# TensorE's attention blocks written out without a loop, and the row maxima sent two groups ahead of SyncE's wait for keys

**Trace summary.** One profiled execution on the slowest core, in us unless ns is written; L12 is line 12 of the kernel. 1 busy time (PEld: TensorE's weight loads), 2 busy tenths in 40 slices (PEclk: granted clock), 3 DMA queues, 4 the chain that ended last, 5 costly groups with the idle time before them and its releaser, 6 DMA issues. The chain is left out here.

```text
span 4184.0 us, 92779 instructions
## 1 busy us (share of the span) xinstructions
PE 3988.5 (95%) x30812; PEld 1975.2 (47%) x30812; DVE 3459.0 (83%) x4528; ACT 2711.0 (65%) x4969; POOL 843.8 (20%) x553
## 2 busy tenths in 40 slices
PE   9979999999999999999999999999999899999998
PEld 5633333333333333333333333333333599999998
DVE  9967888988887879788788898898889678777775
ACT  4427777877786768677677787787778533333333
POOL 6512000000000000000000000000000377877775
PEclk9968988988897979789788898898889999999999
DMA  8972023114111400331050113013201122222220
GB/s 300 342 152 68 28 44 56 33 30 64 33 33 34 65 28 28 46 54 34 27 67 27 33 41 60 27 34 57 44 27 57 59 79 80 80 80 80 79 74 33
DMA packets 315662, 273.83 MB, mean 65 GB/s; under 512 B 156593, under 2 KB 225201, under 8 KB 315314
## 3 DMA queue, kind: packets, MB, share of 16 engines
q1 hardware_dynamic: 314194, 264.36, 25.3%
q0 software_dynamic: 1120, 4.19, 0.3%
HBM read 157.30 MB, written 110.10 MB: 64 GB/s over the span
## 5 line engine op out<-in xcount | busy, mean ns | idle before, releaser
L731 DVE TENSOR_REDUCE half_max<-first_ps 128x2 f32<-128x1024 f32 x2038 | 2429.7, 1216 | 437.0 <-PE first_ps L590 430.9
L697 ACT ACTIVATE probs<-score_ps 128x512 f32<-128x512 f32 x4096 | 2225.2, 596 | 772.4 <-PE score_ps L604 673.1
L616 PE MATMUL pv_ps<-probs,v_s 128*32 128x256 f32 x16384 | 1447.9, 428 | 23.4 <-ACT o_sb L707 23.2
L604 PE MATMUL score_ps<-q_s,k_s 49*128 49x512 f32 x4096 | 1132.8, 541 | 109.2 <-issue 97.3
L604 PEld LDWEIGHTS score_ps<-q_s,k_s 49*128 49x128 f32 x4096 | 423.1, 198 | 1087.5 <-ACT probs L697 966.3
L590 PE MATMUL first_ps<-k_s,q_s 48*128 48x512 f32 x4076 | 908.1, 437 | 23.0 <-PEq L189 9.9
L616 PEld LDWEIGHTS pv_ps<-probs,v_s 128*32 128x32 f32 x16384 | 336.0, 112 | 848.8 <-issue 566.2
L846 POOL TENSOR_TENSOR num<-num,rden 128x1024 f32<-128x1024 f32 x2 | 4.7, 2370 | 2845.2 <-DMA rden<-rden_d 2845.2
L1021 ACT ACTIVATE act_f<-fc_ps,b 128x512 f32<-128x512 f32 x256 | 174.7, 683 | 449.7 <-PE fc_ps L974 447.6
L590 PEld LDWEIGHTS first_ps<-k_s,q_s 48*128 48x128 f32 x4076 | 434.4, 209 | 63.8 <-DVE half_max L731 51.8
L1098 DVE CAST a_hi<-act_f 128x512 fp32r<-128x512 f32 x256 | 268.9, 1051 | 132.6 <-ACT act_f L1021 132.4
(11 more groups left out here) (108 smaller groups left out, 2539.1 us busy)
## 6 DMA issues: line engine op xcount, KB each, us to landing
q_s<-q_hi_d SPq DMA_DIRECT2D x512, 64.0 KB, 2.1
o_d<-o_sb SPq DMA_DIRECT2D x128, 256.0 KB, 2.0
x_t<-x_c_in SPq DMA_DIRECT2D x32, 512.0 KB, 5.7
q_hi_d<-q_hi SPq DMA_DIRECT2D x32, 512.0 KB, 4.4
q_lo_d<-q_lo SPq DMA_DIRECT2D x32, 512.0 KB, 4.9
k_s<-k_hi_d SPq DMA_DIRECT2D x128, 128.0 KB, 4.2
q_s<-q_lo_d SPq DMA_DIRECT2D x256, 64.0 KB, 2.1
x_res<-x_in SPq DMA_DIRECT2D x32, 512.0 KB
```

Source lines behind the costliest of these rows:

```text
L604: pe.matmul(bank(s, u)[:, :], k_s[g][at, a, t * P:(t + 1) * P], q_s[g][at, a, :], start=True, stop=True).then_inc(scored, 1)
L616: last = pe.matmul(pv_ps[h * VC:(h + 1) * VC, queries], v_s[g][:, t, h, :], probs[s % 2][:, h, queries], start=t == 0 and part == 0, stop= ...
L697: nc.scalar.activation(probs[s % 2][:, u, :], bank(s, u)[:, :], ACT.Exp).then_inc(exped, 1)
L731: dve.reduce_max(half_max[g % 2][:, :, a * TT + t, keys], first_ps[keys][:, :, :], AX.X)\
```

**Timings so far.**

| what | value |
|---|---|
| time, median of 3 runs (lowest to highest) | 4223.25 us (4206.92 to 4233.9) |
| the profiled execution's own time, and its span | 4185.98 us, 4184.0 us |
| PE busy in the span | 3988.5 us (95%) |
| DVE busy | 3459.0 us (83%) |
| ACT busy | 2711.0 us (65%) |
| mean granted TensorE clock of the span | 0.908 |
| instruction queue q8 | 296 packets, 4.85 MB, 0.5% of the DMA engines |

**Computes.**

```python
q = x @ q_w.T + q_b
xd = conv1d(x, conv_w, stride=2, groups=C) + conv_b
k, v = xd @ k_w.T + k_b, xd @ v_w.T + v_b
att = softmax((q @ k.T) * D ** -0.5)          # per head: 2048 x 1024
x = layernorm(x + (att @ v) @ out_w.T + out_b)
h = layernorm(x) * ln_gamma + ln_beta
y = silu(h @ w1 + fc1_bias)
x = layernorm(x + 0.5 * (y @ w2 + fc2_bias))
```

**Change tried.** TensorE's 31 loop iterations become straight code, with thresholds of waits that are constants. In SyncE's program `load_max` for the group two ahead is issued at the end of a group, behind the store of its outputs; in the blocks that load keys, the wait for those keys and the load of the next queries come after it.

```diff
             def one_block(n, refill, next_kv):
                 for g in groups:
-                    if g + 1 < G:
-                        load_max(n, g + 1)
-                    elif refill:
-                        load_max(n + 1, 0)
-
-                    if refill:
-                        if next_kv is None:
-                            sp.wait_ge(scored, 4 * (STEPS * n + KT * (g + 1)))
-                        else:
-                            sp.wait_ge(pv_done, STEPS * n + KT * (g + 1) + 2)
-                            sp.wait_ge(begun, 1)
-                            load_kv(sp, e, next_kv, g)
-                            sp.wait_ge(kv_loaded[g], KVL * (next_kv + 1))
+                    if refill and next_kv is None:
+                        sp.wait_ge(scored, 4 * (STEPS * n + KT * (g + 1)))
                         sp.wait_ge(begun, 1)
                         load_q(sp, e, n + 1, g)
+                    elif refill:
+                        sp.wait_ge(pv_done, STEPS * n + KT * (g + 1) + 2)
+                        sp.wait_ge(begun, 1)
+                        load_kv(sp, e, next_kv, g)
...
                     sp.dma_start(heads, o_sb[g % 2][:, :]).then_inc(o_stored[g % 2], 16)
+                    if g + 2 < G:
+                        load_max(n, g + 2)
+                    elif refill:
+                        load_max(n + 1, g + 2 - G)
+                    if refill and next_kv is not None:
+                        sp.wait_ge(kv_loaded[g], KVL * (next_kv + 1))
+                        sp.wait_ge(begun, 1)
+                        load_q(sp, e, n + 1, g)
...
+            load_max(0, 1)
             with sp.Fori(0, B - 1) as b:
...
-            with pe.Fori(0, NB - 1) as n:
-                one_block(n, True)
-            one_block(NB - 1, False)
+            for n in range(NB):
+                one_block(n, n < NB - 1)
```

**After the run.** Faster: a run takes 9.8% less time than it did.

| what | before | after |
|---|---|---|
| time, median (lowest to highest) | 4215.09 us (4197.8 to 4233.9, 4 runs) | 3805.58 us (3794.98 to 3809.36, 4 runs) |
| span of the profiled execution | 4184.0 us | 3807.5 us |
| mean granted clock of the span | 0.908 | 0.987 |
| last weighing of values in the attention stage | 3292.50 us | 2915.37 us |

The ratio is 0.9024, with a 95% interval from 0.8977 to 0.907. The profiled executions differ by 376.5 us, and the attention stage ends 377.1 us earlier, so the gain lies in it alone. The runs also lie closer together than before: 14 us from the lowest to the highest, against 36 us.

What follows compares the result with a forecast made beforehand. The prediction took TensorE to bound the kernel in attention, busy 2752.62 of 2885 us. It summed 91.5 + 11.1 + 254 = 357 us, taking 4223 to about 3866 us, and forecast 3870 us, range 3790 to 4030 us.

Steps and rivals of the forecast that it cites:

- the pauses called "issue": TensorE in attention: 91.5 us idle in 29 pieces, those of about 3 us at the loop's back edge; written-out code removes them.
- the half clock is the larger part: TensorE in attention: time at half clock is the largest part of the gain, 254 of 357 us.
- the full clock holds without idle pieces: TensorE in attention: without idle pieces the full clock should hold, as from 3400 to 3600 us with TensorE busy throughout.
- The term that was mis-sized is the clock's: TensorE in attention: 22% of 2885 us, about 635 us, at half clock; 40% of that is 254 us.
- the earlier sending of maxima: TensorE's waits for row maxima in attention: sending them earlier removes most of 11.1 us.
- The rival by which ScalarE's and VectorE's own back edges would now hold TensorE: Their kept loops pause as long and hold TensorE; perhaps half the gain remains, near 4040 us; no chance of its own.
- The rival by which straight code stalls for instructions: TensorE's straight code stalls twice as often, at half clock: another 345 us, near 4570 us; slower by over 1%: 0.03.

**Why the prediction was right, and what it mis-sized.**

The main cause of the measured outcome is that TensorE no longer stops at the back edge of its loop. Before, it stopped at 30 of them for 97.3 us in all, and at each of them it ran at half clock, for 655.4 us in all; at 36 matmuls against 60 in 6 us, that half clock cost 0.40 x 655.4 = 262 us. Together these are 359 of the 377 us by which the attention stage became shorter in the profiled executions. At three of the 30 the half clock had begun 1.6 to 3.3 us before the stop, behind a wait for row maxima; but with the loop kept and no such wait left, all 30 pauses had their spell, so the back edge alone is enough. A loop with two blocks in its body, hence 14 pauses in place of 30, took 3979.96 us, between 4215.09 us of before and 3805.58 us of after. Pauses of 3 us put into straight code brought a spell at half clock nine times out of nine.

- The prediction said that the pauses called "issue" come from the back edge and go with it. This was right: from 280 to 2915 us none is left in after. The Trainium skill, "Runtime: NRT & Kernel Launch", section "Instruction fetch mechanics", states that a taken branch to a target outside the window of instructions at hand forces a fetch before execution goes on. The trace agrees in that straight code never stopped in this way and each back edge did, for 2.0 to 5.8 us, and in that one or two packets of the instruction queue start within 1.7 us before to 1.0 us after the start of each of the 30 pauses, with the longer pauses where there are two; that the fetch is what TensorE waits for was not isolated here.
- It said that the half clock is the larger part, and that the full clock holds without idle pieces. This was right too: the granted clock stayed at 1.00 from 330 to 2900 us. The Trainium skill, "TensorE: Matmul & The Clock Gate", section "Why this matters for your kernels", advises against idle gaps between bursts of matmuls because the clock falls back. The trace agrees: each of nine pauses of about 3 us put into straight code was followed by half clock, 279.9 us in all.
- The term that was mis-sized is the clock's: 254 us were put in for it, from a mean granted clock of 0.89 over 405 to 3290 us. In that window before had 647 us at half clock, which the rounded mean made 635; the window left out 29 us of the first back edge's spell; and after has 9 us more half clock at the start of the stage than before. So 667 us were saved, worth 267 us. The first pause, 5.79 us, was left out likewise, as the waits were read from 430 us on. This makes the sum 375 instead of 357 us, for an execution with a span of 4184.0 us. The prediction also passed over 22.4 us of short waits for ScalarE's copies of the outputs in its account of TensorE's idle time; they stayed in after (23.4 us), so it did no harm.
- The other part of the miss, 3870 us forecast against 3805.58 us measured, is that the terms came from that execution while they were taken off a median of 4223.25 us. The medians of before and after differ by 409.5 us where the profiled executions differ by 376.5 us. Slower executions of before had more half clock to lose: the mean granted clock was 0.909 in one of 4192.11 us and 0.896 in one of 4248.63 us, which is 763 and 883 us at half clock, and 0.40 x 120 = 48 us of the 56 us between them.
- The prediction gave the earlier sending of maxima 11.1 us. In the kernel with TensorE's loop it brought nothing measurable (4225.65 us against 4229.22 us of before, ratio 1.0002). In the kernel without that loop it is worth 74 us: with TensorE written out alone the time was 3879.95 us, against 3805.58 us with both. There the maxima that SyncE sends behind its wait for keys and its own back edge came up to 4.19 us late, and six such waits of TensorE brought 119.5 us at half clock. In before the longest wait for maxima was 1.48 us; that TensorE's own slowness at block ends hid the rest is likely but not shown. Counting a wait by its length in the profile of before missed this, and also that four of the ten waits there had half clock behind them.
- The rival by which ScalarE's and VectorE's own back edges would now hold TensorE did not come true. After shows one wait of 0.3 us for VectorE in the stage, and none for ScalarE's exponentials. The rival by which straight code stalls for instructions fell as well: from 280 to 2915 us the trace of after has no "issue" wait.

**What to carry to other kernels.**

Where TensorE bounds a stage, read the granted clock behind each of its idle pieces and charge the piece with the slow spell behind it: here 3.2 us of pause cost about 12 us, (97.3 + 262) / 30. Take the stage's slow time from fine windows, not from a rounded mean, and check whether a second source of idleness grows once the first is gone, as the waits for maxima did here, from 11.1 to 21.3 us. If the code can't be written out in full, fewer turns with a longer body help roughly in proportion to the back edges that go: 16 of 30 fewer brought 235 of the 409.5 us here.

**What the runs showed of the hardware that was not expected.**

- Short idle pieces were enough for the half clock, and not with certainty. Six of eight pauses of 1.52 us had a spell, and so had four waits of 1.19 to 1.48 us in before; a pause of 2.01 us at a back edge of the loop with two blocks had none. None of nine pauses of 0.67 us had one of its own, nor had eight waits of 0.17 to 0.84 us with TensorE written out alone and six of 0.60 to 1.07 us in before.
- How long a spell lasts did not follow from the pause ahead of it. Behind nine pauses of about 3 us the clock stayed at half for 10.2 to 44.4 us. The times of the kernel with these pauses spread with it: 3930.11 us at a mean granted clock of 0.962, 4052.33 us at 0.927.
- Straight code loaded less through the instruction queue than the loop did: 206 packets and 3.38 MB against 296 and 4.85 MB. The 90 packets more are three for each of the 30 back edges; with 14 back edges there were 249, or 43 more than in straight code.
- With two blocks in the body the pause at a back edge was 2.0 to 2.7 us, and with one block mostly 2.5 to 3.7 us. The former had one packet of the instruction queue around their start, and 25 of 30 of the latter two. Why the number differs stays open.
- SyncE's back edge, in the kernel with TensorE written out alone, cost its queue 2.95 to 3.03 us at five of six turns and 0.19 us at the other one. The cause stays open.
